# Layer-2 aggregation of a graph network by one level of Strassen's scheme (Winograd's form) on Trainium2

**Profiler page.** How to read it: one execution, slowest core, us unless ns; L and a number is a source line. 1 busy time by engine, 2 the same in 40 slices (tenths; PEclk the granted TensorE clock), 3 DMA queues, 4 the chain that set the end, 5 groups by cost and what they waited for, 6 DMA issues and landing times.

```text
span 873.4 us, 14965 instructions
## 1 busy us (share of the span) xinstructions
PE 845.7 (97%) x5830; PEld 580.4 (66%) x5830; DVE 619.9 (71%) x1685; ACT 346.9 (40%) x427; POOL 30.1 (3%) x44
## 2 busy tenths in 40 slices
PE   6889999999999999999999999999999999999996
PEld 5776566676676777777787877876455555555585
DVE  3789858776697688788798788798455464464465
ACT  4799767566564565455464442122000000000000
POOL 1110000000000000000000000000000000000000
PEclk9899999999999999999999999999999999999999
DMA  8754799966788799899999999990211011011000
GB/s 308 249 194 145 248 331 297 271 190 188 225 227 236 197 238 233 232 244 243 270 249 264 262 263 194 173 159 11 46 44 33 26 34 39 24 33 41 25 26 25
DMA packets 229030, 147.14 MB, mean 168 GB/s; under 512 B 149728, under 2 KB 220768, under 8 KB 220768
## 3 DMA queue, kind: packets, MB, share of 16 engines
q1 hardware_dynamic: 228688, 145.92, 63.8%
q10 hardware_dynamic: 272, 0.26, 0.1%
HBM read 76.94 MB, written 33.55 MB: 127 GB/s over the span
## 4 chain that ended last, share of the span: by engine, by line
issue 89%; DVE 4%; PE 3%; ACT 2%; POOL 1%; DMA 1%; POOLq 0%; DVEq 0%; ACTq 0%
PE ps L476 2%; PE ps L465 1%; DVE values L1004 1%; DVE mask L927 1%; ACT square_junk L729 1%; PE ps L490 1%; ACT similar L738 1%; DVE mask L922 1%; DMA Ph<-in_L_gnn_W_dram 1%; ACT edges L748 0%; DVE exps_split L1033 0%; DVE Ph L1060 0%; POOL rstd L438 0%; DVE Pl L1060 0%; DVE mask L956 0%
## 5 line engine op out<-in xcount | busy, mean ns | idle before, releaser
L589 PE MATMUL ps<-values,Ph 128*128 128x257 f16 x1024 | 279.1, 273 | 3.1 <-DVE Pl L1060 1.7
L591 PE MATMUL ps<-values,Ph 128*128 128x256 f16 x1024 | 280.0, 273 | 0.0
L593 PE MATMUL ps<-values,Pl 128*128 128x257 f16 x1024 | 278.3, 272 | 0.0
L546 PE MATMUL ps<-similar 128*128 128x512 f16 x864 | 199.5, 379 | 2.3 <-DVE exps_split L1033 2.3
L636 PE MATMUL ps<-mask,values 128*128 128x512 f16 x896 | 195.7, 379 | 0.4 <-DVE mask L956 0.4
L956 DVE TENSOR_SCALAR mask<-words 128x512 uint16<-128x512 uint16 (+1 forms) x544 | 128.0, 280 | 46.4 <-PE ps L636 45.8
L636 PEld LDWEIGHTS ps<-mask,values 128*128 128x128 f16 x896 | 87.6, 98 | 103.6 <-DVE mask L956 0.9
L785 ACT ACTIVATE ps<-ps,exp_bias 128x1024 f32<-128x1024 f32 (+1 forms) x80 | 80.0, 1000 | 160.4 <-PE ps L546 160.4
L1033 DVE TENSOR_TENSOR exps_split<-ps,exps_split 128x1024 f16<-128x1024 f32 (+1 forms) x80 | 89.2, 1115 | 76.4 <-ACT exps_split L794 76.2
L546 PEld LDWEIGHTS ps<-similar 128*128 128x128 f16 x864 | 84.1, 98 | 88.5 <-DVE exps_split L1033 3.2
L748 ACT ACTIVATE edges<-adj_in,minus_half 128x2048 uint8<-128x2048 int32 x64 | 128.6, 2009 | 26.7 <-DMA adj_in<-in_adj_dram 26.7
(11 more groups left out here) (111 smaller groups left out, 540.6 us busy)
## 6 DMA issues: line engine op xcount, KB each, us to landing
adj_in<-in_adj_dram SPq DMA_DIRECT2D x64, 1024.0 KB, 6.0
kept_exps<-exps_split SPq DMA_DIRECT2D x112, 256.0 KB, 3.4
X<-in_x_dram SPq DMA_DIRECT2D x4, 1024.0 KB, 8.9
out_dram<-similar SPq DMA_DIRECT2D x7, 512.0 KB, 2.9
exps_split<-in_x_dram SPq DMA_DIRECT2D x4, 512.0 KB, 4.2
mirror_in<-in_x_dram SPq DMA_DIRECT2D x4, 512.0 KB, 4.9
mirror_in<-kept_exps SPq DMA_TRANSPOSE x112, 4.4
similar<-values SPq DMA_TRANSPOSE x64, 2.4
```

What stands on the lines that cost most here:

```text
L546: last = nc.tensor.matmul(sim_ps[k % 2][:, kk * SW:(kk + 1) * SW], similar[:, hj, d, ds(jb * P, P)], similar[:, hi, d, s * SW:(s + 1) * SW ...
L589: nc.tensor.matmul(out_ps[:, t, 0:D + 1], hi, row[:, 0:D + 1], start=first and kk == 0, stop=False, skip_group_check=True)
L591: nc.tensor.matmul(out_ps[:, t, 0:D], hi, row[:, LOW:LOW + D], start=False, stop=False, skip_group_check=True)
L593: last = nc.tensor.matmul(out_ps[:, t, 0:D + 1], lo, row[:, 0:D + 1], start=False, stop=end and kk == 1, skip_group_check=True)
```

**Timings so far.**

- median of 3 runs: 873.62 us (873.31 to 874.48)
- profiled execution: its own time, its span: 875.51 us, 873.4 us
- mean granted TensorE clock: 0.995 of full
- busy: TensorE, VectorE, ScalarE, GpSimd: 845.7, 619.9, 346.9, 30.1 us
- first aggregation matmul starts: 600.6 us
- 512-column aggregation matmuls; half-width ones: 896; 256
- feature matmuls of 128 x 128 by 256 columns: 384
- half-precision multiply, 128 x 1024 and smaller, on VectorE: 0.63 us mean

**Task.**

```
x = layernorm(x + layer0(x))         # x: 4096 x 256 float32, adj: 4096 x 4096 int32 of 0 and 1
x = layernorm(x + layer1(x))

layer0: Wh = x @ W.T; softmax over edges (and self) of the cosine similarities of the rows of Wh; alpha @ Wh
layer1: mask = (adj > 0); deg = row sums of mask
        agg = mask @ x / max(deg, 1)
        relu(concat(x @ W_self + b_self, agg @ W_nb + b_nb) @ W_comb + b_comb)
```

**Change tried.** The aggregation `mask @ x1` is done by one level of Strassen's scheme in Winograd's form. The mask is split into 2 x 2: block q's rows of the upper and the lower 2,048 (a pair is blocks p and p + 4), and the upper and the lower 2,048 columns. x1 is split likewise into upper and lower rows and two halves of 128 features. Seven products, in seven PSUM banks, stand in place of eight.

- Four differences of x1's quarters (T1 to T4) are made on GpSimd, and split into a high part (ScalarE) and a low part (VectorE), for three of the four parts within the last attention block.
- For each of 8 steps of a pair ("duo": two row tiles in each half) VectorE unpacks two operands of 2,048 elements and forms S1 to S4 with four half-precision operations of 1,024 elements; three sets of buffers are used in turn.
- Behind a pair, ScalarE takes four products out of PSUM, GpSimd makes four dependent additions, VectorE three more, and ScalarE and VectorE split the result. The features of a pair are worked out one 128-row tile per step, in one PSUM bank, behind the steps of the next pair; those of the last pair come behind its last product.
- x1's scale is 512 in place of 2,048. The last block is no longer aggregated in halves, and the aggregate, x1, feature and result buffers lie elsewhere.

The diff, cut to its core; the old functions that it removes are those shown above.

```diff
...
-X1_SCALE = 2048.0
+X1_SCALE = 512.0
+PAIRS = NS // 2
+DUOS = 8
+SLOTS = 3
+TERMS = ("P1", "P5", "P7", "P6", "P2", "P4", "P3")
...
+        T1 = adj_in[:, 1, :].bitcast(f16).rearrange("p (h t d) -> p h t d", h=2, d=P)
+        T2 = edges[:, :, :].rearrange("p e n -> p (e n)").bitcast(f16).rearrange("p (h t d) -> p h t d", h=2, d=P)
+        T3, T4 = (similar[:, i, :, 0:N // 2].rearrange("p h (t d) -> p h t d", d=P) for i in range(2))
+        t1, t2, t3, t4 = (late[:, i, 1024:1536].rearrange("p (b d) -> p b d", d=P) for i in range(4))
...
+        slot_pairs = [(mask_flat, exps_split[:, :, :, :, :, :].rearrange("p a k t h n -> p (a k t h n)")),
+                      (mirror_flat.bitcast(u16)[:, 0:4096], mirror_flat[:, 4096:8192]),
+                      (Ph[:, :, :, :].rearrange("p q k w -> p (q k w)").bitcast(u16),
+                       Pl[:, :, :, :].rearrange("p q k w -> p (q k w)"))]
+        edge = [a.rearrange("p (j i c w) -> p j i c w", j=2, i=2, c=2) for a, _ in slot_pairs]
+        edge16 = [a.bitcast(f16).rearrange("p (j i c w) -> p j i c w", j=2, i=2, c=2) for a, _ in slot_pairs]
+        S = [a.rearrange("p (m c w) -> p m c w", m=4, c=2) for _, a in slot_pairs]
+        part1, part5 = (M[:, :, :].rearrange("p k d -> p (k d)") for M in (M1, M2))
+        part6, part7 = (mixed[:, 2 * i:2 * i + 2, :].rearrange("p t d -> p (t d)") for i in range(2))
...
+        DUO_ORDER = [(b, ch) for ch in range(2) for b in range(SUB - 1)] + [(SUB - 1, ch) for ch in range(2)]
+        def block_of(q):
+            return q // 2 + q % 2 * PAIRS
...
+            with pool.Fori(0, NS - 1) as row:
+                power(row)
+            def differences(upper, lower, n, at):
+                since(pool, t_split, at)
+                nc.gpsimd.tensor_tensor(out=t1[:, :, :], in0=upper[:, :, P:D], in1=upper[:, :, 0:P], op=ALU.subtract)
+                nc.gpsimd.tensor_tensor(out=t3[:, 0:n, :], in0=lower[:, :, P:D], in1=upper[:, 0:n, P:D],
+                                        op=ALU.subtract).then_inc(t_first, 1)
+                pool.wait_ge(t_first, at + 1)
+                nc.gpsimd.tensor_tensor(out=t2[:, 0:n, :], in0=lower[:, :, P:D], in1=t1[:, 0:n, :],
+                                        op=ALU.subtract).then_inc(t_second, 1)
+                pool.wait_ge(t_second, at + 1)
+                nc.gpsimd.tensor_tensor(out=t4[:, 0:n, :], in0=lower[:, :, 0:P], in1=t2[:, 0:n, :],
+                                        op=ALU.subtract).then_inc(t_made, 1)
+            pool.wait_ge(ln_done, NS - 1)
+            pool.wait_ge(masked, UPS * (NS - 1) + 1)
+            for c in range(NC):
+                differences(Xc[:, c, 0:SUB, :], Xc[:, c, SUB:BITS - 1, :], SUB - 1, c)
+            power(NS - 1)
+            pool.wait_ge(ln_done, NS)
+            differences(X[:, NT // 2 - SUB:NT // 2, :], X[:, NT - SUB:NT, :], SUB, NC)
+            def add_parts(p):
+                pool.wait_ge(parts_kept, 4 * p + 4)
+                nc.gpsimd.tensor_tensor(out=part6, in0=part1, in1=part6, op=ALU.add).then_inc(parts_added, 1)
+                pool.wait_ge(parts_added, 4 * p + 1)
+                nc.gpsimd.tensor_tensor(out=part7, in0=part6, in1=part7, op=ALU.add).then_inc(parts_added, 1)
+                pool.wait_ge(parts_added, 4 * p + 2)
+                nc.gpsimd.tensor_tensor(out=part6, in0=part6, in1=part5, op=ALU.add).then_inc(parts_added, 1)
+                pool.wait_ge(parts_added, 4 * p + 3)
+                nc.gpsimd.tensor_tensor(out=part5, in0=part7, in1=part5, op=ALU.add).then_inc(parts_added, 1)
+            for p in range(PAIRS):
+                add_parts(p)
+                if p > 0:
+                    power(NS + 2 * p - 1)
+                power(NS + 2 * p)
+            power(2 * NS - 1)
...
+            def term(name, g, c):
+                b, ch = DUO_ORDER[g % DUOS]
+                t = NC * b + 2 * ch + c
+                m, s = edge16[g % SLOTS], S[g % SLOTS]
+                upper, lower = x1s[:, t, :], x1s[:, t + NT // 2, :]
+                if name == "P1":
+                    return m[:, 0, 0, c, :], (upper[:, 0:P], upper[:, LOW:LOW + P])
+                if name == "P2":
+                    return m[:, 1, 0, c, :], (lower[:, 0:P], lower[:, LOW:LOW + P])
+                if name == "P3":
+                    return s[:, 3, c, :], (lower[:, P:D], lower[:, LOW + P:LOW + D])
+                if name == "P4":
+                    return m[:, 1, 1, c, :], (T4[:, 0, t, :], T4[:, 1, t, :])
+                if name == "P5":
+                    return s[:, 0, c, :], (T1[:, 0, t, :], T1[:, 1, t, :])
+                if name == "P6":
+                    return s[:, 2, c, :], (T2[:, 0, t, :], T2[:, 1, t, :])
+                return s[:, 1, c, :], (T3[:, 0, t, :], T3[:, 1, t, :])
+            def multiply(g, names):
+                p, j = g // DUOS, g % DUOS
+                if p == 0:
+                    done = NC + 1 if DUO_ORDER[j][0] == SUB - 1 else 2 * DUO_ORDER[j][1] + 2
+                    pe.wait_ge(x1_split, done)
+                    pe.wait_ge(t_split, done)
+                pe.wait_ge(duo_edges, g + 1)
+                for name in names:
+                    bank = TERMS.index(name)
+                    if name in ("P5", "P7", "P6", "P3"):
+                        pe.wait_ge(duo_sums, 4 * g + 1 + ("P5", "P7", "P6", "P3").index(name))
+                    if p > 0 and j == 0:
+                        if bank < 4:
+                            pe.wait_ge(parts_kept, 4 * (p - 1) + bank + 1)
+                        else:
+                            pe.wait_ge(agg_ready, 4 * (p - 1) + {"P2": 1, "P3": 2, "P4": 3}[name])
+                    for c in range(2):
+                        moving, halves = term(name, g, c)
                         for h in range(2):
+                            last = nc.tensor.matmul(ps[:, bank, :], halves[h], moving,
+                                                    start=j == 0 and c == 0 and h == 0,
+                                                    stop=j == DUOS - 1 and c == 1 and h == 1, skip_group_check=True)
+                    if name == TERMS[-1]:
+                        last.then_inc(duo_used, 1)
+                    elif j == DUOS - 1:
+                        last.then_inc(term_done, 1)
...
+            def own_tile(q, t, bank):
+                pe.wait_ge(x1t_in[q % 2], 16 * 2 * SUB * (q // 2 + 1))
                 pe.wait_ge(m_split, 1)
+                last = times_m(ps[:, bank, 0:D], x1T[q % 2], t, 0)
+                if t == SUB - 1:
+                    last.then_inc(own_done, 1)
+            def neighbour_tile(q, t, bank):
+                pe.wait_ge(agg_copied, q + 1)
+                times_m(ps[:, bank, D:2 * D], aggT[q % 2], t, 1).then_inc(feat_done, 1)
+            def features(n):
+                since(pe, feat_sum, n)
+                own_tile(n // SUB, n % SUB, 7)
+                neighbour_tile(n // SUB, n % SUB, 7)
+            first, second = TERMS[0:4], TERMS[4:7]
+            multiply(0, first)
+            multiply(1, first)
+            pe.wait_ge(mixed_done, SUB * NS)
+            multiply(0, second)
+            multiply(1, second)
+            for g in range(2, PAIRS * DUOS):
+                multiply(g, TERMS)
+                if g > DUOS:
+                    features(g - DUOS - 1)
+            n = (PAIRS - 1) * DUOS
+            features(n - 1)
+            for t in range(SUB):
+                pe.wait_ge(parts_kept, 4 * (PAIRS - 1) + t + 1)
+                own_tile(NS - 2, t, t)
+            pe.wait_ge(agg_ready, 4 * (PAIRS - 1) + 3)
+            pe.wait_ge(feat_sum, n)
+            for t in range(SUB):
+                own_tile(NS - 1, t, SUB + t)
+            for t in range(SUB):
+                neighbour_tile(NS - 2, t, t)
+            for t in range(SUB):
+                neighbour_tile(NS - 1, t, SUB + t)
...
+            def high_differences(at, t0, t1_, step, n):
+                act.wait_ge(t_made, at + 1)
+                if n == SUB - 1:
+                    nc.scalar.mul(T1[:, 0, t0:NT // 2:step, :], t1[:, :, :], X1_SCALE)
+                for T, t in ((T2, t2), (T3, t3), (T4, t4)):
+                    last = nc.scalar.mul(T[:, 0, t0:t1_:step, :], t[:, 0:n, :], X1_SCALE)
+                last.then_inc(t_hi, 1)
...
+                high_differences(c - 1, c - 1, NT // 2 - SUB, NC, SUB - 1)
...
+            def keep_parts(p):
+                if p == 0:
+                    act.wait_ge(m_split, 1)
+                since(act, agg_copied, 2 * p)
+                for i, part in enumerate((part1, part5, part7, part6)):
+                    act.wait_ge(term_done, 6 * p + i + 1)
+                    nc.scalar.mul(part, ps[:, i, :], 1.0 / (MASK_ONE * X1_SCALE)).then_inc(parts_kept, 1)
+            def high_aggregates(p):
+                for i, part in enumerate((part1, part6, part7, part5)):
+                    since(act, feat_done, SUB * (2 * p - 1 + i // 2))
+                    act.wait_ge(agg_ready, 4 * p + i + 1)
```

(145 more changed lines are left out.)

159 lines of the change are left out of this document (10 added, 149 removed).

**Outcome.** Run time went up by 2.9%.

The kernel with the change takes 900.71 us (898.26 to 901.12, 4 runs), the kernel before 874.05 us beside it: ratio 1.029, 95% interval 1.0273 to 1.0307. It is slower by 26.7 us; 869 us and faster was forecast, with 858 to 883 us as the range. The profiled span is 899.1 us against 873.4, mean granted clock 0.974 against 0.995.

A forecast was written before the change was run, and what follows sets the result against it. TensorE was taken as the bound in the aggregation: 27.8 us saved, 10.4 us of features leaving it, 21 us of longer tail, net -17.2 us. With 13 us added, 873.6 us became 869 us, range 858 to 883.

The forecast's parts named there:

- what leaves TensorE: Aggregation stretch: 128 fewer wide matmuls save 27.8 us, and 8 feature tiles, 10.4 us, move behind the last product.
- a longer tail: Behind the last aggregation matmul: both blocks of the last pair finished there, 31 us against 10.1 before, +21 us.
- 13 us of delays ahead of and in the aggregation: Added costs: +6 us in the last attention tile, +5 us stalls at the aggregation's start, +2 us at pair boundaries.
- what is added in the last attention block: Last attention tile, VectorE already busy 19.66 of 20 us: three groups of low differences, about 2 us each, +6 us.
- the stalls at the start of the aggregation: Aggregation's start: VectorE preparations of about 4 us stand beside the normalisation and the splits, +5 us of stalls.
- stalls of 2 us at pair boundaries: Aggregation stream: VectorE needs about 7 of TensorE's 7.3 us a step, so only pair boundaries stall, +2 us.
- The way to a slower kernel that the prediction named: GpSimd's additions over 2 us each, VectorE over 7.3 us a step; boundaries and many steps stall, about 880 us; slower: 0.24.
- VectorE's serial part: Tail, VectorE alone: eight feature tiles 11 us, twice statistics, power and scaling 10 us, then the store 3 us.
- GpSimd's additions and the splits: Tail, ahead of the feature tiles: four chained GpSimd additions at 1.2 us each, VectorE's additions and splits, about 7 us.

**Why the prediction was wrong.**

The prediction had the change faster, 869 us in place of 873.6; it took 900.7 us. It added up what leaves TensorE (38 us, of which 10 us are feature tiles that only move) against a longer tail (21 us more) and 13 us of delays ahead of and in the aggregation. The saving that the change is made for was right. Three terms of cost were too small: the tail by 13.9 us, what is added in the last attention block by 10.7 us, and the stalls at the start of the aggregation by 9.5 us. Against these 34 us, stalls of 2 us at pair boundaries did not come, and 2 us more than forecast left the stretch of the aggregation, 1.3 of them as nine feature tiles moved behind the last product and not eight. That leaves 30 us, the miss in the profiled spans (25.7 us longer, 4 us shorter forecast).

The main cause of the outcome: one level of Strassen's scheme took 28 us off TensorE, but moved work to where nothing hides it, ahead of the first product and behind the last one. VectorE, which was full ahead of it, got more work and was held up by GpSimd; behind it two blocks wait to be finished in place of half a block. With GpSimd's differences cut to four elements the kernel took 883.2 us, 17.5 us less, the largest effect of one edit. With VectorE's low halves cut as well, the split of the fused weights moved behind the preparations and the ready features put ahead of those that wait for transposes, it took 862.8 us, 0.987 of the kernel before. That last kernel leaves the values of the differences out, so no kernel here that computes the whole result was faster than the one before.

**The aggregation (forecast: as much as 128 of 1,024 wide matmuls less, 27.8 us): right.** Where nothing waits, 896 matmuls of 512 columns at 0.216 us are 193.5 us; 1,024 were 221 us. With those costs out the stretch from the first to the last product was 223.4 us against 262.7 before, and the difference of 39.3 us is these 28 us and the nine feature tiles of 1.31 us. A preparation took VectorE 4 us, as estimated, no step in the middle was short of it, and no pair boundary stalled: GpSimd's additions took 1.27 us each (up to 1.73), near the 1.2 us of the estimate. The way to a slower kernel that the prediction named, GpSimd's additions of over 2 us each and a VectorE slower than TensorE in the stream (chance of a slower kernel 0.24), is not what happened.

**The last attention block (forecast +6 us, measured +16.7 at the first product): the step that failed in its mechanism.** The prediction counted only what is added to VectorE, three groups of low halves at 2 us, and put GpSimd's differences at nothing. They were not free. A half-precision multiplication of two SBUF tensors on VectorE takes 0.42 us alone, and 1.21 us while GpSimd forms a difference of 384 elements (1.05 us). The twelve differences in the last attention block stretch VectorE's operations by about 8.7 us, and the next four those up to the first preparation by 3 more, among them two with one tensor in: a scaling of 128 x 32 elements (1.04 us in place of 0.18) and the unpacks (2.08 us for two in place of 1.29). With the 5.2 us that the low halves take this makes 17 us, estimated from the trace, for the 16.7. With the differences cut to four elements and every other operation as large as in the change, the first product came 12.7 us earlier. With VectorE's low halves small and the differences there, it came 6.2 us earlier, near the 6 us that had been counted. Both are good to 3 us, as the first product starts between 614.3 and 617.3 us in four traces of kernels that are alike up to there. The Trainium skill, "SBUF — State Buffer", section "SBUF: two separate sides", has a rule for operations with two tensors: an instruction of VectorE with two SBUF inputs and one of GpSimd that reads SBUF exclude each other for the whole instruction. The trace agrees in the pace, with 1.13 us from one VectorE operation to the next beside 1.14 us between GpSimd's, and 0.34 us where GpSimd is idle. It agrees in the other direction too: a GpSimd operation of 4 elements took 0.20 us by itself and 1.91 us when it was issued just behind a VectorE operation of 2.02 us.

**The start of the aggregation (forecast +5 us of stalls, measured 14.5).** From 617.3 to 653.3 us TensorE did 25 groups of four matmuls, 21.6 us of work in 36.1 us. 8.85 us of it was one wait: VectorE came to the split of the fused weights, and waited 8.0 us for ScalarE, which in its own order stood behind the splits of the last block's differences, and so behind GpSimd, which needed 6.9 us for those; 2.98 us of it went to the first difference, which started beside a split on VectorE and takes 1.26 us alone. Shorter waits of 0.7 and 1.1 us, for the second preparation and for the attention's result, come on top. The prediction summed the work of VectorE and never followed this chain over three engines. With that split moved behind two more preparations the kernel took 894.3 us, 6.4 us less. Another part is the clock: around the two long waits (4.34 us ahead of the first product, 8.85 us here) the granted clock is 0.92 and 0.80 of full in the stretches up to 648.3 us and 0.67 in the next 5 us. Behind each wait groups of four matmuls start up to 1.7 us apart, at the 1.2 GHz level, in place of 0.86. That costs 1.7 and 1.6 us, some 3.3 of the 14.5 us.

**The tail (forecast 31 us, measured 44.9; 10.1 before).** VectorE's serial part was right: eight tiles at 1.38 us, two blocks of statistics, power and scaling at 5 us, and the store, 24.4 us against 24. Wrong was the time from the last product to the first of these tiles, for GpSimd's additions and the splits: 7 us forecast and 20.5 measured. Two things were left out. TensorE worked in an order in which the last block's own features, whose transposed x1 could be loaded only when a buffer came free at 857.6 us and took 10.2 us, stood ahead of features that were ready; with the order turned the kernel took 893.2 us, 7.5 us less, and the first tile came 13.5 us behind the last product. And VectorE, ahead of the last pair, still had an earlier block to finish, with its own statistics and scaling, and that stays in the 13.5 us. That VectorE's chain and no other sets the end from there on is shown by cutting two of its three operations a tile to four columns: the chain fell from 24.4 to 20.3 us. TensorE's features ran at a granted clock of 0.80 there, 10.07 us for 72 matmuls, beside the chain except for those ahead of its first tile.

**The range.** Its upper end, 883 us, was set by one rival at a time. The three misses have the same sign and add up: all are work or waits at the two ends of the stage, where the sum counted each engine's own work and not what it waits for on another.

**What to carry to other kernels.**

An algorithm that saves matmuls costs preparation and combination: price it at the first and the last step, where nothing runs beside them, and not by the steady middle. Here the middle gave 28 us and the edges took 54: 16.7 us ahead of the first product, 14.5 at the start of the aggregation, and 23 in the tail beside the feature tiles that only moved there. Work on GpSimd was not free next to a full VectorE: where the two work at once on SBUF, count it on both. Whether the differences cost less at another place or on another engine, no run tried. And where an engine's program has a wait for another engine's product in it, follow that chain to its start, and put the ready work ahead of it.

**What the runs showed of the hardware.**

- GpSimd and VectorE held each other up on SBUF in both directions. GpSimd's difference of 512 float32 elements took 1.26 us alone and 4.19 us where it started beside VectorE's 2.02 us operation with two SBUF inputs and two unpacks behind it; with differences of 4 elements, the first took 1.91 us beside such an operation, the next 0.20 us. VectorE's 0.69 us additions of 1,024 elements took 1.64 us beside differences of 1.60 us.
- Not every VectorE operation was held. One that reads PSUM and one SBUF tensor (exponentials, 128 x 512) kept its 0.68 us beside a difference of 0.99 us. A scaling of one SBUF tensor of 128 x 32 float32 elements took 1.04 us in place of 0.18.
- Eight DMA transposes of 128 x 256 half-precision elements in one queue took 10.2 us, 1.3 us each.
- TensorE's clock was granted at 0.80 in the tail though it worked 10.07 of 11 us there: it had stood idle for 8.34 us just before.
